# Last net of a two-layer graph network: the residual's sum made later on GpSimd, part of the centring moved to ScalarE, clears and marks moved into the dense stage

**Profile.** One profiled execution on the slowest core, in us unless ns is written; L12 is line 12 of the kernel. 1 busy time (PEld: TensorE's weight loads), 2 busy tenths in 40 slices (PEclk: granted clock), 3 DMA queues, 4 the chain that ended last, 5 costly groups with the idle time before them and its releaser, 6 DMA issues. The chain is left out here.

```text
span 4904.0 us, 131841 instructions
## 1 busy us (share of the span) xinstructions
PE 3882.2 (79%) x30816; PEld 3447.7 (70%) x30817; DVE 3580.8 (73%) x14481; ACT 2544.5 (52%) x7033; POOL 3295.4 (67%) x3447
## 2 busy tenths in 40 slices
PE   5887889997699999996797877777777777777762
PEld 3676679986698888885684766666666666666662
DVE  5777778876588887775684877777777777777767
ACT  5776767775577777774343433333333333333331
POOL 3677777777777777777000777777777777777771
PEclk8999999998899999998895988888888888888886
DMA  7223245542455555553761222222222222222231
GB/s 221 57 62 72 62 111 144 144 114 69 110 142 144 144 141 143 139 141 90 240 211 30 55 54 54 54 54 54 54 54 54 54 54 54 54 54 54 54 51 32
DMA packets 830295, 450.74 MB, mean 92 GB/s; under 512 B 661959, under 2 KB 694890, under 8 KB 829886
## 3 DMA queue, kind: packets, MB, share of 16 engines
q1 hardware_dynamic: 722046, 210.98, 21.1%
q0 software_dynamic: 108128, 238.36, 16.7%
HBM read 324.52 MB, written 140.90 MB: 95 GB/s over the span
## 5 line engine op out<-in xcount | busy, mean ns | idle before, releaser
L1397 POOL DMA_INDIRECT messages<-msg,place x1708 | 1659.8, 972 | 552.8 <-issue 508.7
L1690 POOL DMA_INDIRECT xg<-x_nodes,source x1660 | 1582.5, 953 | 516.8 <-issue 503.2
L1787 PE MATMUL ps_l<-xg,ewT 128*128 128x129 f32 x3320 | 578.1, 325 | 565.4 <-DMA xg<-x_nodes,source 534.7
L1787 PEld LDWEIGHTS ps_l<-xg,ewT 128*128 128x128 f32 x3320 | 482.1, 222 | 668.4 <-issue 557.8
L1832 ACT COPY ewT<-ps_ewT 128x512 f32<-128x512 f32 x415 | 242.8, 585 | 1325.7 <-PE ps_ewT L1776 1284.3
L1747 DVE SCALAR_TENSOR_TENSOR sums<-sums,shrink,ps_l 128x129 f32 x1660 | 579.4, 349 | 235.4 <-PE ps_l L1787 35.8
L1767 PE MATMUL ps_w<-ident,meta_l 128*128 128x128 f32 x3320 | 732.7, 349 | 10.0 <-DVE other L1717 10.0
L1767 PEld LDWEIGHTS ps_w<-ident,meta_l 128*128 128x128 f32 x3320 | 646.1, 242 | 47.7 <-DVE other L1717 10.4
L1260 PE MATMUL ps_filter<-weights,soft 128*128 128x128 f32 x3416 | 507.8, 293 | 126.4 <-DVE soft L1105 123.9
L1112 DVE SCALAR_TENSOR_TENSOR msg<-ps_filter,meta_ring,hdst 128x128 f32<-128x128 f32 x1708 | 479.7, 344 | 156.8 <-PE ps_filter L1260 147.5
L1260 PEld LDWEIGHTS ps_filter<-weights,soft 128*128 128x128 f32 x3416 | 424.6, 195 | 235.2 <-DVE soft L1105 178.1
(11 more groups left out here) (342 smaller groups left out, 6747.9 us busy)
## 6 DMA issues: line engine op xcount, KB each, us to landing
msg_in_early<-messages SPq DMA_DIRECT2D x420, 258.0 KB
msg_in_late<-messages SPq DMA_DIRECT2D x192, 258.0 KB, 2.8
messages<-msg,place POOLq DMA_INDIRECT x1708
meta_l<-meta_by_dst SPq DMA_DIRECT2D x1660, 2.0 KB
xg<-x_nodes,source POOLq DMA_INDIRECT x1660
f_ones<-filters_by_dst SPq DMA_DIRECT2D x854, 20.0 KB
meta_ring<-meta_by_dst SPq DMA_DIRECT2D x854, 4.0 KB
filters_by_dst<-in_edge_attr POOLq DMA_DIRECT2D x1, 4640.0 KB, 53.8
```

The source lines that it names most:

```text
L1397: pool.indirect_dma_start(t.messages, bass.IndirectOffsetOnAxis(ap=place[:, u, k:k + 1], axis=0), msg[:, u, k, :], None).then_inc(scattere ...
L1690: pool.indirect_dma_start(xg[u][:, k, 0:D], None, t.x1_dram, bass.IndirectOffsetOnAxis(ap=source[u][:, k:k + 1], axis=0)).then_inc(gathere ...
L1787: last = nc.tensor.matmul(ps_sum[half][:, col:col + MSG], share[b][:, k, :], xg[u][:, k, :], start=True, stop=True)
```

**Timings so far.**

| what | us |
|---|---|
| time, median of 3 runs (4888.01 to 4891.71) | 4891.54 |
| the profiled execution, its own time | 4905.6 |
| span of the profile | 4904.0 |
| TensorE busy | 3882.2 (79%) |
| VectorE busy | 3580.8 (73%) |
| ScalarE busy | 2544.5 (52%) |
| GpSimd busy | 3295.4 (67%) |
| GpSimd's gathers of the attention, 1660 | 1582.5, mean 953 ns |

**Computes.**

```python
def _layernorm(x, axis=-1, eps=1e-05):
    m = jnp.mean(x, axis=axis, keepdims=True)
    v = jnp.var(x, axis=axis, keepdims=True)
    return (x - m) / jnp.sqrt(v + eps)
...
        # _L1_gnn_ref, the last net
        seg_max = jax.ops.segment_max(edge_weight, tgt, num_segments=N)
        ew = jnp.exp(edge_weight - seg_max[tgt])
        denom = jax.ops.segment_sum(ew, tgt, num_segments=N)
        alpha = ew / denom[tgt]
        agg = jax.ops.segment_sum(alpha[:, None] * x[src], tgt, num_segments=N)
        agg = _proj_normalize(agg)
        self_feat = x @ W_self + b_self
        nb_feat = agg @ W_nb + b_nb
        comb = _proj_normalize(0.5 * (self_feat + nb_feat))
        mu = jnp.mean(comb, axis=-1, keepdims=True)
        var = jnp.var(comb, axis=-1, keepdims=True)
        out = (comb - mu) / jnp.sqrt(var + LN_EPS) * gamma + beta
        return out
...
    x = _layernorm(x + _L0_gnn_ref(...), axis=-1)
    x = _layernorm(x + _L1_gnn_ref(...), axis=-1)
```

**Change tried.** In the dense stage VectorE first makes `fresh`, and GpSimd clears `sums` once the last transposes have read it; the attention does neither any more. In the last stage GpSimd waits for the first root to be asked for before it makes `x_beta`. The first quarter of the centring stays as it was. For the other three, ScalarE computes (comb - mean) * gain block by block, and VectorE multiplies a whole quarter by gamma and adds a whole quarter of `x_beta` in one instruction each. The statistics of a quarter follow right behind its sum. ScalarE's later waits count on from there.

```diff
--- before.py
+++ after.py
@@ -1498,6 +1498,7 @@
 
 
 ACT_BLOCKS = 4
+NONE = BIG / 2
 
 
 def first_layer_out(nc, t):
@@ -1578,6 +1579,9 @@
         def _(dve):
             v = nc.vector
             chain = Chain(dve, dve_step)
+            chain.then(v.memset(t.fresh[:, 0:1], 1.0))
+            chain.then(v.tensor_tensor(t.fresh[:, 1:], t.first_fine[:, 1:], t.first_fine[:, 0:P * Q1 - 1], ALU.not_equal))
+            chain.then(v.tensor_scalar(t.fresh[:, :], t.fresh[:, :], 2 * NONE, -NONE, ALU.mult, ALU.add))
             for q in range(B + 3):
                 if q < B:
                     dve.wait_ge(pre_made, q + 1)
@@ -1609,6 +1613,11 @@
                     last = v.tensor_scalar(t.x_nodes[:, b, :], t.x_nodes[:, b, :], mean[:, b:b + 1], rstd[:, b:b + 1], ALU.subtract, ALU.mult)
                 last.then_inc(dve_normal, 1)
 
+        @block.gpsimd
+        def _(pool):
+            pool.wait_ge(aggT_made, B)
+            nc.gpsimd.memset(t.sums[:, :], 0.0)
+
         @block.sync
         def _(sp):
             for q in range(4):
@@ -1635,7 +1644,6 @@
 
         W = STEP
         N = NW1 // W
-        NONE = BIG / 2
         meta = [sb(f"meta_l1{u}", [P, STEP, 4]) for u in range(BODY)]
         source = [sb(f"source{u}", [P, STEP], I32) for u in range(BODY)]
         xg = [sb(f"xg{u}", [P, STEP, MSG]) for u in range(BODY)]
@@ -1645,7 +1653,7 @@
         below = [sb(f"minus_top{u}", [P, W]) for u in range(BODY)]
         new = sb("new_max", [P, 1 + BODY * W])
         diff, lost, shrink = ([sb(f"{x}{u}", [P, W]) for u in range(BODY)] for x in ("diff", "lost", "shrink"))
-        fresh = sb("fresh", [P, P * Q1])
+        fresh = t.fresh
         grown, share = [sb(f"ew{u}", [P, STEP * P]) for u in range(2)], [sb(f"ewT{u}", [P, STEP, P]) for u in range(2)]
         ps_w, ps_ewT, ps_sum = ps("ps_w"), ps("ps_ewT"), ps("ps_l1")
         xT = [sb(f"x1T{u}", [P, 4 * P]) for u in range(2)]
@@ -1697,12 +1705,7 @@
         def _(dve):
             v = nc.vector
             chain = Chain(dve, sem("l1_start"))
-            chain.then(v.memset(t.sums[:, :], 0.0))
             chain.then(v.memset(new[:, BODY * W:BODY * W + 1], NONE))
-
-            chain.then(v.memset(fresh[:, 0:1], 1.0))
-            chain.then(v.tensor_tensor(fresh[:, 1:], t.first_fine[:, 1:], t.first_fine[:, 0:P * Q1 - 1], ALU.not_equal))
-            chain.then(v.tensor_scalar(fresh[:, :], fresh[:, :], 2 * NONE, -NONE, ALU.mult, ALU.add))
 
             def classify(j, u):
 
@@ -1871,6 +1874,7 @@
 
         @block.gpsimd
         def _(pool):
+            pool.wait_ge(asked, 1)
             for q in range(4):
                 rows = slice(q * QB, (q + 1) * QB)
                 nc.gpsimd.tensor_tensor(x_beta[:, rows, :], t.x_nodes[:, rows, :], t.gb[:, 1, :][:, None, :].to_broadcast([P, QB, D]), ALU.add).then_inc(x_beta_ok, 1)
@@ -1919,21 +1923,30 @@
             chain.then(v.reciprocal(gain, roots))
             chain.then(v.tensor_tensor(gain, gain, unit, ALU.mult))
 
-            for q in range(4 + 1):
-                if q < 4:
-                    for b in range(q * QB, (q + 1) * QB):
+            v.scalar_tensor_tensor(shift, mean, -1.0, gain, ALU.mult, ALU.mult).then_inc(asked, 1)
+
+            wide = [P, QB, D]
+            for q in range(4):
+                rows = slice(q * QB, (q + 1) * QB)
+                if q == 0:
+                    for b in range(QB):
                         last = v.scalar_tensor_tensor(comb[:, b, :], comb[:, b, :], mean[:, b:b + 1], t.gb[:, 0, :], ALU.subtract, ALU.mult)
                     last.then_inc(centred, 1)
+                    dve.wait_ge(centred, 1)
+                    dve.wait_ge(x_beta_ok, 1)
+                    for b in range(QB):
+                        last = v.scalar_tensor_tensor(comb[:, b, :], comb[:, b, :], gain[:, b:b + 1], x_beta[:, b, :], ALU.mult, ALU.add)
+                    last.then_inc(y_ok, 1)
+                else:
+                    dve.wait_ge(act_normal, q)
+                    v.tensor_tensor(comb[:, rows, :], comb[:, rows, :], t.gb[:, 0, :][:, None, :].to_broadcast(wide), ALU.mult).then_inc(centred, 1)
                     dve.wait_ge(centred, q + 1)
                     dve.wait_ge(x_beta_ok, q + 1)
-                    for b in range(q * QB, (q + 1) * QB):
-                        last = v.scalar_tensor_tensor(comb[:, b, :], comb[:, b, :], gain[:, b:b + 1], x_beta[:, b, :], ALU.mult, ALU.add)
-                    last.then_inc(y_ok, 1)
-                if q >= 1:
-                    dve.wait_ge(y_ok, q)
-                    for b in range((q - 1) * QB, q * QB):
-                        last = v.bn_stats(stats[:, b, :], comb[:, b, :])
-                    last.then_inc(stats_ok, 1)
+                    v.tensor_tensor(comb[:, rows, :], comb[:, rows, :], x_beta[:, rows, :], ALU.add).then_inc(y_ok, 1)
+                dve.wait_ge(y_ok, q + 1)
+                for b in range(q * QB, (q + 1) * QB):
+                    last = v.bn_stats(stats[:, b, :], comb[:, b, :])
+                last.then_inc(stats_ok, 1)
             dve.wait_ge(stats_ok, B + 5)
             moments(nc, chain, stats, mean, var, scratch)
             v.tensor_scalar(squares, var, LN_EPS, None, ALU.add).then_inc(asked, 1)
@@ -1973,7 +1986,13 @@
                 if q == 1:
 
                     square_roots(nc, act, squares, roots, asked, made, 0, 1)
-            square_roots(nc, act, squares, roots, asked, made, 1, 3)
+            square_roots(nc, act, squares, roots, asked, made, 1, 2)
+            act.wait_ge(asked, 4)
+            for q in range(1, 4):
+                for b in range(q * QB, (q + 1) * QB):
+                    last = s.activation(comb[:, b, :], comb[:, b, :], ACT.Identity, bias=shift[:, b:b + 1], scale=gain[:, b:b + 1])
+                last.then_inc(act_normal, 1)
+            square_roots(nc, act, squares, roots, asked, made, 4, 1)
             act.wait_ge(gain_ok, 1)
             for q in range(4):
                 for b in range((q + 1) * QB - ACT_BLOCKS, (q + 1) * QB):
@@ -1984,7 +2003,7 @@
         def _(sp):
             for q in range(4):
                 sp.wait_ge(dve_normal, q + 1)
-                sp.wait_ge(act_normal, q + 1)
+                sp.wait_ge(act_normal, 3 + q + 1)
                 sp.dma_start(out[q * QB * P:(q + 1) * QB * P, :].rearrange("(b p) d -> p b d", p=P), comb[:, q * QB:(q + 1) * QB, :]).then_inc(out_stored, 16)
             sp.wait_ge(out_stored, 64)
 
@@ -2052,7 +2071,7 @@
         t.x_nodes = sb("x_nodes", [P, NBP, D])
         t.regs_fine, t.first_fine = sb("regs_fine", [2, P * Q1], I32), sb("first_fine", [P, P * Q1])
         sum_messages(nc, t, a["x"])
-        t.comb = sb("comb", [P, NBP, D])
+        t.comb, t.fresh = sb("comb", [P, NBP, D]), sb("fresh", [P, P * Q1])
         first_layer_out(nc, t)
         attention(nc, t)
         second_layer_out(nc, t, out)
```

**Estimate beforehand.** In three stretches (attention start, head of the last stage, centring) the path to the end runs through VectorE. The terms 5.7 - 0.5 + 0.7 + 8.6 = 14.5 us give 4877 us (0.30%), range 4870 to 4885.

**Effect.** New time over old: 0.9973, so close to no change.

The changed kernel takes 4882.65 us (median of 22 runs) against 4894.26 us for the kernel before (median of 22 runs). The ratio is 0.9973, with a 95% interval of 0.9964 to 0.9983: between 8 and 18 us less, about 13 us (0.0027 x 4894). One of the 22 runs of the changed kernel was slow, 10853.71 us at a granted clock of 0.31 where the others had 0.88, and is left out of the ratio; without it the median is 4881.72 us. The profiled execution after took 4888.84 us and its span is 4887.2 us, 16.8 us under the span before.

A forecast was written before the change was run, and what follows sets the result against it.

The forecast's parts named there:

- First gather: Start of attention: without clearing and marks, VectorE's cast waits for metadata, estimated landed at 2686; 5.7 of 8.8 us come back.
- Dense stage: Dense stage: the marks may delay VectorE's first op by up to 1 us; 0.5 us booked as lost.
- x_beta on GpSimd: Head of last stage: two held VectorE ops freed, 4.1 us; factor's tensor_tensor held 3.4, reciprocal not; net gain 0.7 us.
- Centring: Last stage's centring: four quarters take 29.1 us instead of 37.9, 0.25 goes to the shift; gain 8.6 us.
- The strongest way to the other side: Attention start and last stage: late metadata, first gather unmoved, x_beta holds four VectorE ops; 4893.5 us; within 0.2% given 0.15.

**Why the prediction was right, and which terms were off.**

The forecast was 4877 us, 14.5 us less than before, 0.30%. The change took 0.27% off, with an interval of 0.17% to 0.36%, and its median of 4882.65 us lies in the forecast range of 4870 to 4885. The median of the kernel before over the same 22 runs was 4894.26, 2.7 us above the median from which the forecast started. The gain in the traces was larger than forecast, 16.8 us; about 1.5 us of it (1.00 + 0.43 + 0.05 + 0.03) fell in stretches that the change does not touch, and belongs to no term of the forecast.

**Main cause.** The kernel is faster because VectorE's path to the end got shorter in two places: the centring of the last stage, from 37.98 to 28.94 us, and the wait for the first gather of the attention, from 11.41 to 5.21 us behind the start of that stage. Together they are 15.2 of the 16.8 us between the two traces.

**First gather.** The forecast was that GpSimd's gathers follow each other with gaps of only 0.30 us, so that their start sets the end, and that the clearing and the marks on VectorE (8.8 us in the forecast, 8.92 from 2682.86 to 2691.78 in the trace) delay it only until the metadata takes over as the last to come. Both held: the first gather came 6.20 us sooner against 5.7 forecast, and from it to the last stage the traces differ by 0.43 us in 2106. The term was 0.5 us small because the landing of the metadata was estimated at 2686 us, 4.6 behind the start of the stage, and VectorE's cast started on it 4.19 behind. With the clearing alone back on VectorE (5.65 us long) the first gather came 3.09 us later, and the way from it to the last stage was no shorter (2106.44 us), so the delay was not made up. With the marks alone back (3.0 us of work) it still waited for the metadata, 5.46 us behind the start of the stage against 5.21. Part of the size is chance: in three more runs with the changed code at this place the first gather came 5.22, 5.24 and 6.27 us behind the start, so against the one trace of the kernel before the gain is 5.1 to 6.2 us. So the clearing was the part worth moving; the marks alone would have fitted.

**Dense stage.** Half a microsecond was booked as lost there, for VectorE's first operation being late behind the marks. It was not: it came 3.13 us behind TensorE's first transposes, and 3.06 before. The stage took 0.79 us more, in which VectorE's lateness shows as 0.07. TensorE's busy time in the stage grew by the other 0.72 (88.07 to 88.79), at a mean granted clock of 0.62 against 0.63, and no run ties that to the change.

**x_beta on GpSimd.** The forecast was that two VectorE operations would be freed (4.1 us), that the factor's tensor_tensor would be held for one GpSimd addition instead (3.4 us), and that the reciprocal would not be: 0.7 us net. The trace has 0.84: 0.25 and 0.19 us for the two, 3.46 for the factor's, 0.48 for the reciprocal. The part of the change that put x_beta later mostly moved the stall. With x_beta started after the first batch of products instead, the factor's operation took 0.21 us, the stretch lost another 3.25 us, and the products beside the additions took no longer (30.16 us against 30.15, and 30.20 in the kernel before with no addition beside them). The held operation ended at 4808.55, when the first of GpSimd's additions (from 4804.79, 14.72 us for four) was just over. What is held depends on the operation. A tensor_tensor with both inputs in SBUF was. So was a tensor_scalar, though it reads one tensor in SBUF: it took 3.56 us beside the additions in the kernel before, and 0.19 without them. A scalar_tensor_tensor that reads PSUM and SBUF was not, nor were the statistics or the reciprocal. Why the tensor_scalar was held and the reciprocal, which also reads one tensor, was not, no run here tested. In the Trainium skill, the page "SBUF — State Buffer", section "Who interferes with whom", says that a VectorE instruction with two SBUF inputs contends with a GpSimd instruction that reads SBUF. These traces agree, with 3.46 us against 0.21.

**Centring.** 8.6 us were forecast and 9.04 came. The durations of the forms were right: 1.87 and 1.89 us for the wide ones, forecast as 1.9 from the wide tensor_tensor that makes the marks (a comparison, which the forecast calls a product), and ScalarE stayed ahead, with 39 blocks in 15.12 us against 5.1 a quarter. The total was 0.4 us better because a quarter in the wide form took 6.36 us (4855.34 - 4848.98, product to product) where 6.5 had been allowed, three times. What the forecast did not separate is where this gain comes from; before the experiments the whole of it was put down to the wide form, and that was wrong. With the same ScalarE share and 13 narrow products in place of each wide one, the centring took 33.88 us: 4.94 us belong to the wide form, and 4.10 to the rest of the change, ScalarE's taking over the mean and the gain. That part exists because an operation that reads a value per partition costs more: 13 blocks took 3.49 us with a value per partition, and 2.69 with the same operation and a constant, 0.06 us a block. For three quarters this gives 3 x (0.80 + 0.78) = 4.7 us. About 0.6 of it is paid back: the shift now lies in the stretch (0.13), and the statistics follow right behind their sum, which made even the unchanged first quarter take 9.60 us, where a middle one took 9.47 before. The Trainium skill, page "VectorE: DVE Perf Modes", section "The TRN2 errata", gives (N + 151) / 0.96 ns for an fp32 tensor_tensor add of N elements, which is an estimate of 1.89 us for 1664. The trace has 1.89.

**The strongest way to the other side** had the first gather stay where it was and x_beta hold four VectorE operations, for 4893.5 us (4894.0 if the 0.5 us booked for the dense stage is counted there too, which its sum left out). Neither happened: the metadata landed about 4 us into the stage, and one operation was held.

**What to carry to other kernels.**

Work that stands ahead of a stage's first gather is worth moving only as far as the next input to arrive: of 8.9 us of clears and marks moved away here, 6.2 came back, and the marks, 3 us, could have stayed. On VectorE, let another engine apply the values per partition, and then treat whole tiles at once: 13 blocks cost 3.50 us with a value per partition, 2.70 without, and 1.87 as one operation. When GpSimd has an addition to do beside VectorE, start it under operations that did not wait here: products that read PSUM and SBUF, statistics, a reciprocal. Keep it away from a tensor_tensor with both inputs in SBUF (3.46 us for an operation of 0.21) and from a tensor_scalar in SBUF (3.56 for 0.19).

**What the runs showed of the hardware.**

**A clear on GpSimd held nothing.** GpSimd's memset of the sums ran from 2634.35 for 5.69 us; the tensor_tensor of VectorE that reads SBUF twice and started in its midst took 0.68 us, as the same operation did before it (2631.00) and behind it (2644.20). Timelines of GpSimd and VectorE in the changed kernel:

```profile
2634.35 5.69 POOL L1619 MEMSET sums<- 128x6708 f32 x1 [302.61 <-PE ps_aggT L1535]
```
```profile
2636.70 0.68 DVE L1595 TENSOR_TENSOR act_o<-positive_o,soft_o 128x512 f32<-128x512 f32 x1
```

The same section of the Trainium skill's page "SBUF — State Buffer" limits this conflict to GpSimd instructions that read SBUF, not ones that only write it. This trace agrees.

**The spread of the whole time.** TensorE does the same work in the dense stage in every run here, and the stage took 92 to 112 us: it is longer where the granted clock is lower. Windows over the dense stage (us, busy us of each engine, granted clock as a share of 2.4 GHz, DMA share, GB/s), of the kernel before, the changed kernel, the one with x_beta after the factor, and the one with the clearing back:

```profile
2569.76:2681.39 111.63, 88.07 (x286) 57.47 (x286) 48.50 (x136) 41.54 (x71) 0.00 (x0) 0.63 0.11 31
```
```profile
2568.76:2681.18 112.42, 88.79 (x286) 57.51 (x286) 51.45 (x139) 41.54 (x71) 5.69 (x1) 0.62 0.11 31
```
```profile
2571.60:2666.20 94.60, 70.97 (x286) 47.55 (x286) 51.47 (x139) 41.57 (x71) 5.69 (x1) 0.76 0.13 37
```
```profile
2569.61:2661.64 92.03, 69.46 (x286) 46.35 (x286) 51.37 (x139) 41.56 (x71) 0.00 (x0) 0.77 0.13 38
```

With two levels, 1.2 and 2.4 GHz, a mean of 0.62 to 0.63 means about three quarters of the stage at 1.2 GHz, and 0.76 to 0.77 about half of it; TensorE is busy for three quarters or more of the stage in all four. The stage alone thus differs by 20 us from one profile to another (112.42 and 92.03), more than the whole change is worth, so a single time of this kernel says nothing about the change. What decides the clock in a run stays open.

**A late start.** The clearing of 6708 columns on VectorE started 1.47 us behind GpSimd's first memset of the stage, both in the kernel before (2682.86 against 2681.39) and with the clearing put back (2663.11 against 2661.64), while in the changed kernel, where a memset of one column is VectorE's first operation, it started 0.08 us behind (2681.26 against 2681.18). The traces put the wait down to nothing, and no run here looked further.
